# VectorE multiplies and transposes an expert's h before it prepares the expert three further on

## What was changed

On VectorE, step e first does `mult` and `turn` of expert e, and after them `index` of expert e+3 and `hot` of expert e+5. Before, these two came first. The operations, their buffers and what each waits for are the same, as is the order on every other engine. The overflow part of step e still comes last.

```diff
             for e in range(NX):
                 if e % PLACES == 0:
                     dve.load(over[e % 16:e % 16 + PLACES], vrow[:, e:e + PLACES])
+                dve.wait_ge(s_sg, e + 1)
+                if e >= 1:
+                    dve.wait_ge(s_hT, e)
+                mult(0, bank[GU_BANK[e % 2]]).then_inc(s_h, 1)
+                dve.wait_ge(s_h, e + 1)
+                turn(hT[e % 2], 0).then_inc(s_hT, 1)
                 i = e + LEAD
                 if i < NX:
                     dve.wait_ge(s_look, i + 1)
                     if i >= PLACES:
                         dve.wait_ge(s_scat[i % 2], 16 * ((i - PLACES) // 2 + 1))
                     index(i % PLACES).then_inc(s_place2, 1)
                     if i + 2 < NX:
                         hot(i % 2, rank[:, i + 2], 0).then_inc(s_hot, 1)
-                dve.wait_ge(s_sg, e + 1)
-                if e >= 1:
-                    dve.wait_ge(s_hT, e)
-                mult(0, bank[GU_BANK[e % 2]]).then_inc(s_h, 1)
-                dve.wait_ge(s_h, e + 1)
-                turn(hT[e % 2], 0).then_inc(s_hT, 1)
```

## The computation

```python
probs = jax.nn.softmax(x @ Wr, axis=-1)              # 625 tokens, E = 64 experts
top_w, top_i = jax.lax.top_k(probs, 6)
top_w = top_w / jnp.sum(top_w, axis=-1, keepdims=True)
gate = jnp.zeros((N, E)).at[jnp.arange(N)[:, None], top_i].set(top_w)
for e in range(E):                                   # D = F = 512, f32 weights, 3 MB per expert
    routed = routed + (silu(x @ Wg[e]) * (x @ Wu[e])) @ Wd[e] * gate[:, e:e + 1]
# and two shared experts over all tokens
```

## Baseline

| what | before |
|---|---|
| median of 3 runs | 960.37 us (958.34 to 960.47) |
| profiled execution, its own time | 955.47 us |
| its span | 953.6 us |
| PE busy | 822.2 us (86%) |
| DVE busy | 777.2 us (81%) |
| silu of the first and of the last expert start at | 368.4 and 923.0 us |
| window 550 to 600 us | PE busy 50.00, DVE 40.57, ACT 15.03 us; granted clock 1.00; 413 GB/s |
| window 850 to 900 us | PE busy 49.45, DVE 37.21, ACT 13.79 us; granted clock 1.00; 393 GB/s |

### Its profile

The page is one execution under the profiler, slowest core; times in us unless marked ns, Lnnn a source line. Parts: engine busy times, 40 slices in busy tenths (PEclk is TensorE's granted clock), DMA queues, the critical chain, the costliest instruction groups (busy, mean ns, idle before and its releaser), DMA issues. The chain is left out here.

```text
span 953.6 us, 21665 instructions
## 1 busy us (share of the span) xinstructions
PE 822.2 (86%) x7565; PEld 530.8 (56%) x7565; DVE 777.2 (81%) x2212; ACT 242.3 (25%) x514; POOL 291.2 (31%) x271
## 2 busy tenths in 40 slices
PE   2478888977669299999999999999999999999971
PEld 1244444544334296666556577667666766566540
DVE  7998999999898878778767777787878778778656
ACT  2212111122311342232222222332233222223220
POOL 5666443433300103223212333223222333223110
PEclk9689999899899699999999999999999999999995
DMA  8855687766578924999989999999999999999986
GB/s 269 288 165 167 215 269 242 214 207 222 167 201 313 387 94 171 336 344 368 418 310 347 398 414 414 416 400 406 396 361 343 416 414 408 398 389 392 390 313 234
DMA packets 68745, 300.73 MB, mean 315 GB/s; under 512 B 13730, under 2 KB 14119, under 8 KB 42164
## 3 DMA queue, kind: packets, MB, share of 16 engines
q1 hardware_dynamic: 49064, 254.21, 69.4%
q0 software_dynamic: 17280, 38.48, 12.6%
q10 hardware_dynamic: 2252, 6.06, 1.7%
HBM read 290.26 MB, written 26.62 MB: 332 GB/s over the span
## 5 line engine op out<-in xcount | busy, mean ns | idle before, releaser
L1250 DVE TENSOR_TENSOR arena<-arena 128x288 f32 (+1 forms) x640 | 235.3, 441 | 13.2 <-POOL spare L717 4.4
L1915 PE MATMUL bank<-arena,low 128*64 128x256 f32 x2048 | 235.1, 382 | 0.0
L1495 DVE STREAM_TRANSPOSE low<-low 32x128 f32<-32x128 f32 x512 | 207.0, 404 | 8.3
L1915 PEld LDWEIGHTS bank<-arena,low 128*64 128x64 f32 x2048 | 141.4, 137 | 66.9 <-issue 0.7
L1932 PE MATMUL bank<-arena,low 128*64 128x256 f32 x1392 | 163.5, 383 | 8.6 <-DMA arena<-in_L_ffn_Wd_dram 7.9
L1757 PE MATMUL bank<-arena,multi 128*32 128x256 f32 x1584 | 118.8, 432 | 59.5 <-DVE arena L1250 59.5
L758 POOL DMA_INDIRECT low<-xr_d,idx x64 | 98.4, 1538 | 228.7 <-DVE place L1482 176.7
L762 POOL DMA_INDIRECT y_d<-low,place x64 | 66.5, 1039 | 232.0 <-ACT low L1010 202.1
L1932 PEld LDWEIGHTS bank<-arena,low 128*64 128x64 f32 x1392 | 99.7, 138 | 64.4 <-issue 10.9
L1757 PEld LDWEIGHTS bank<-arena,multi 128*32 128x32 f32 x1584 | 59.4, 122 | 113.1 <-issue 45.9
L695 POOL DMA_INDIRECT arena<-xn_d,ssel x79 | 106.4, 1347 | 37.8 <-issue 22.1
(11 more groups left out here) (220 smaller groups left out, 650.8 us busy)
## 6 DMA issues: line engine op xcount, KB each, us to landing
arena<-in_L_ffn_Wg_dram SPq DMA_DIRECT2D x64, 1024.0 KB, 16.4
arena<-in_L_ffn_Wu_dram SPq DMA_DIRECT2D x64, 1024.0 KB, 19.2
arena<-in_L_ffn_Wd_dram SPq DMA_DIRECT2D x64, 1024.0 KB, 17.1
arena<-in_edge_attr_dram SPq DMA_DIRECT2D x88, 256.0 KB, 4.3
arena<-y_d SPq DMA_DIRECT2D x5, 1250.0 KB, 10.3
sums_d<-arena ACTq DMA_DIRECT2D x18, 256.0 KB
arena<-sums_d SPq DMA_DIRECT2D x4, 896.0 KB
arena<-in_L_mix_W_qkv_dram SPq DMA_DIRECT2D x2, 1024.0 KB, 17.6
```

What stands on the lines that cost most here:

```text
L1250: return dve.tensor_tensor(prod[:, buf, 0:n, EXT * p:EXT * p + EXT], x1[b][:, 0:n, bass.ds(i1, EXT)], x2[b][:, 0:n, bass.ds(i2, EXT)], ALU ...
L1495: ins = dve.transpose(to[at:at + 32, :].rearrange("p (c t) -> p c t", c=DC)[:, :, 32 * tb:32 * tb + 32], hh[at_h:at_h + 32, o, 128 * a:128 ...
L1915: ins = pe.matmul(out_bank[64 * h:64 * h + 64, w * HF:(w + 1) * HF], xgT[:, b, k, 64 * o:64 * o + 64], gu[:, slot, w, k, h * HF:(h + 1) * HF],
```

## Expected

The prediction took TensorE to bound the expert loop before, and a 9.6 us floor per expert after; 70 to 85 us more over some 58 experts, against near 962 us if unchanged, gave 1037 us, range 1012 to 1056 us.

## Measured

Run time went up by 10.5%.

The changed kernel takes 1059.82 us (median of 4 runs, 1055.95 to 1065.89), against 960.42 us for the kernel before in the same comparison: a ratio of 1.1055, 95% interval 1.102 to 1.109. The profiled execution spans 1055.8 us where it spanned 953.6, which is 102.2 us more.

What follows compares the result with a forecast made beforehand.

Steps and rivals of the forecast that it cites:

- this floor: Expert loop: a new loop TensorE, ScalarE, VectorE, TensorE was to take at least about 9.6 us per expert.
- the end of the index work: VectorE: index, 1.3 us long, was to follow the transposes and end 5.75 us after the down product starts.
- gate and up "take 3.50 us": TensorE, after the look-up: gate and up were to start at about T+6.1 (T: down product starts) and take 3.50 us.
- the 70 to 85 us that the prediction added: Whole expert loop: total loss expected over some 58 experts, early ones gaining less than the listed ones.
- The sum over the loop: Expert loop: raising 15 listed intervals to 9.6 us adds about 22 us, 1.4 us per expert; some 58 experts give 70 to 85.
- The late gather "without a cost of its own": Gather: leaves about 7 us later, lands 7.7 us after issue, estimated ready before the delayed look-up, so no own cost.
- The overflow parts: VectorE, overflow experts: their own part stands behind index and hot, which may add 0.3 us each.
- The other way it might have gone: TensorE held by weight transfers at 413 GB/s: stalls hide in data waits, time stays near 962 us; same 3%.

## Review

### Why the prediction was right in direction and floor, and too small in size

**Main cause, foreseen.** TensorE looks up the next expert's rows in the one bank that VectorE's index work reads, so the look-up waits until that work is done. The change put the index work behind the multiply and the eight transposes of h, which can only start when gate and up have ended and silu has run. From the start of the down product, where gate and up end, to the look-up that makes 5.85 us; the look-up takes 0.2 to 0.3 us, and 3.5 us of gate and up follow. That is a loop through three engines with a floor of about 9.55 us per expert. Bare experts, those with neither an overflow part nor a shared piece, took 6.03 us before. The prediction put this floor at 9.6 us, and the trace has 9.55 to 9.6 us in step after step (three steps behind an overflow part have 9.3). It put the end of the index work at 5.75 us where its own rows add up to 5.7; the trace has 5.7. Raising each expert's time in the kernel before to 9.55 us lifts 37 of the 62 intervals of the loop and gives 68 us. With only the transposes moved back behind the index work the kernel took 972.96 us (ratio to the kernel before 1.0127), and with the late index work kept but both things that wait for it freed (a second bank for the look-up, row indices computed early) 965.57 us (1.0057), against 1059.82 us (1.1055) for the change.

**The step that failed: gate and up "take 3.50 us".** The prediction took that duration from the kernel before, where TensorE was busy 50.00 of 50 us (550 to 600 us) at a granted clock of 1.00, and let TensorE idle some 3.5 us per bare expert without asking what the clock would do. In the changed kernel, in 12 of the 62 intervals and ahead of them in the first step, gate and up after such waits ran in part or nearly all at 1.2 GHz (granted clock 0.54 from 712.36 to 718.60 us, after TensorE had idled 2.05 and 1.22 us) and took 5.0 to 6.4 us. Over 3.5 us each, the 12 make 24.4 us, right on the path. Extra products that only kept TensorE busy during the waits brought them back to 3.5 us and the kernel to 1033.65 us, 26 us less, with the floor still in place; slow weights or memory can't explain that. The 73 us by which that kernel exceeds the one before lie inside the 70 to 85 us that the prediction added. The Trainium skill describes the pattern in "TensorE: Matmul & The Clock Gate", section "HAM oscillation — how this bites in real kernels": waits for DMA between groups of matmuls let the gate drop, and the next group starts cold. The trace agrees, here with waits for VectorE and for gathered rows: 0.54 after them against 1.00 where they were filled. It agrees in 11 of the 12 bare experts; one kept its clock after 3.36 us.

**The sum over the loop was somewhat too high.** It carried the 22 us of 15 experts, from a stretch with many bare ones, to some 58 of them. That is 1.5 us each and 85 us; it wrote 1.4 us and expected 70 to 85. The whole loop gives 68 us, plus about 5 us in its first step. Of the first 14 intervals 11 were over 9.55 us already. This error hid part of the missing clock term.

**The late gather "without a cost of its own".** Right in this kernel, and only because of the floor: with the row indices early and the floor kept, the kernel took 1053.23 us (1.0971), some 7 us better, of which the loop has 3. But it is a limit of its own. With the floor removed by a second bank and the gather left late, the kernel took 1021.96 us (1.0641), and transposes that waited for gathered rows made 42.8 us of it.

**The overflow parts.** The prediction allowed 0.3 us each for their place behind the index work. Steps with such a part alone took 9.9 to 9.95 us instead of 9.55, so 0.4 us. Once the floor is gone, the down product of such a part waits 1.5 to 1.8 us for its transposes in each of six steps.

**The other way it might have gone,** stalls hidden in waits for weights, did not happen: the median time from issue to landing of the gate weights fell from 16.4 to 6.2 us. TensorE had not been waiting for them: it was busy 50.00 of 50 us in the kernel before. That these transfers were asked for ahead of need and had only queued fits the rings of slots; no run tests it.

### What to carry to other kernels

Before moving work later on a lightly loaded engine, list everything that it releases (here a bank for the next look-up, the indices of a gather, and its place ahead of the overflow part) and follow each release round its loop: the sum of durations on that loop is a floor for the iteration, whatever the busy shares say. Compare the floor with each iteration's own time, not with the mean, since long iterations don't pay for short ones. And where TensorE newly waits, price its next products at the lower clock too (here 5.0 to 6.4 us for 3.5); filling the wait with products that nobody reads is a cheap test.

### What the runs showed that was not expected

- The clock's loss does not follow from the length of the wait alone. Of the 12 bare experts in the changed kernel, 11 lost it. Two of them, of steps 8 and 53, had their idling in one piece, 3.36 and 3.34 us: after the first, gate and up took 3.49 us, after the second 6.35 us. With the row indices computed early and the waits the same (3.35 and 3.34 us) it was the other way round, 6.31 and 3.48 us. What decides it stays open. The rows of the changed kernel:

```profile
460.42 0.27 PE L1904 MATMUL bank<-low 125*128 125x7 bf16 x5 [3.36 <-DVE place L1482]
460.64 3.67 PE L1915 MATMUL bank<-arena,low 128*64 128x256 f32 x32
...
937.18 0.28 PE L1904 MATMUL bank<-low 125*128 125x7 bf16 x5 [3.34 <-DVE place L1482]
937.50 6.53 PE L1915 MATMUL bank<-arena,low 128*64 128x256 f32 x32
```

- The indirect gather landed 7.8 us after issue at the median in the changed kernel and 7.8 us in the same part of the kernel before (500 us to the end of the loop), although the weights' transfers landed three times as fast (gate weights 6.0 against 18.7 us in those stretches). The gather's time did not follow that of the weights.
